# A masked softmax kept transposed: the mask blocks turned by TensorE in bf16 in place of the turned probabilities

## The edit

The softmax is computed on transposed scores: keys on the partitions, queries along the free axis. TensorE no longer turns the probabilities. It turns the 8 mask blocks of a tile instead, from bf16, by a matmul with a bf16 identity, and for blocks that it also has to turn from stored scores it accumulates the mask on top of them in PSUM; for the others VectorE adds the stored scores to the turned mask. The extreme is taken once for each batch instead of each row. The row sums come from a column of ones appended to x_hi, so that the attention matmuls have 258 columns in place of 256. The output of attention has two PSUM banks. x is prepared two tiles at a time from a load of its own, with its low parts made on VectorE; the pipeline starts 14 steps ahead instead of 12.

```diff
-            def transpose_probs(q, loop):
-                until(pe, probs_ready, q + 1, loop, PAIR)
-                for h in range(HALVES):
-                    until(pe, pT_lo_ready, 2 * q - 1 + h, loop, 2 * PAIR)
-                    for c in range(h * PER, (h + 1) * PER):
-                        last = pe.transpose(ps_pT[:, c, :], probs[:, q % 2, c * P:(c + 1) * P], ident[:])
-                    last.then_inc(pT_ready, 1)
             def transpose_scores(q, loop):
-                t = q % TILES
-                if t == TILES - 1:
-                    return
+                c, half = q % TILES, q // TILES % 2
                 until(pe, group_stored, (q // TILES + 1) * GROUPS, loop, 2 * GROUPS)
-                until(pe, low_ready, q, loop, PAIR)
-                for c in range(t + 1, TILES):
-                    last = pe.transpose(ps_sT[:, c * P:(c + 1) * P], scores[:, q // TILES % 2, triangle(c) + t, :], ident[:])
+                until(pe, probs_ready, q, loop, PAIR)
+                until(pe, bits_ready, q + 1, loop, PAIR)
+                for a in range(TILES):
+                    if a < c:
+                        pe.matmul(ps_sT[:, a, :], block_at(half, c, a), ident[:], is_transpose=True, start=True, stop=False)
+                    last = pe.matmul(ps_sT[:, a, :], bits[:, q % BITS_SLOTS, a * P:(a + 1) * P], ident_bits[:], start=(a >= c), stop=True)
                 last.then_inc(sT_ready, 1)
             def attend(q, loop):
...
-                until(pe, o_scaled, q, loop, PAIR)
-                for c in range(TILES):
-                    if c % PER == 0:
-                        until(pe, pT_lo_ready, 2 * q + c // PER + 1, loop, 2 * PAIR)
+                until(pe, o_scaled, q - 1, loop, PAIR)
+                until(pe, pT_lo_ready, q + 1, loop, PAIR)
+                for a in range(TILES):
                     for m, (left, right) in enumerate(((pT_hi, x_hi), (pT_hi, x_lo), (pT_lo, x_hi))):
-                        last = pe.matmul(ps_o[:], left[:, q % 2, c, :], right[:, half, c, :],
-                                         start=(c == 0 and m == 0), stop=(c == TILES - 1 and m == 2))
+                        last = pe.matmul(ps_o[:, q % 2, 0:DS], left[:, q % 2, a, :], right[:, half, a, :],
+                                         start=(a == 0 and m == 0), stop=(a == TILES - 1 and m == 2))
...
+            def raise_pT(q, loop):
+                until(act, probs_ready, q + 1, loop, PAIR)
+                until(act, o_ready, q - 1, loop, PAIR)
+                act.activation(pT_hi[:, q % 2, :, :], probs[:, q % 2, :, :], ACT.Copy).then_inc(pT_hi_ready, 1)
+            def exponentials(q, loop):
+                half, c = q // TILES % 2, q % TILES
+                until(act, neg_max_ready, q // TILES + 1, loop, 2)
+                until(act, masked_ready, q + 1, loop, PAIR)
+                if c > 0:
+                    act.activation(probs[:, q % 2, 0:c, :], ps_sT[:, 0:c, :], ACT.Exp, bias=neg_max[:, half:half + 1], scale=1.0)
+                act.activation(probs[:, q % 2, c:TILES, :], probs[:, q % 2, c:TILES, :], ACT.Exp, bias=neg_max[:, half:half + 1],
+                               scale=1.0).then_inc(probs_ready, 1)
+            def mask_scores(q, loop):
+                c, half = q % TILES, q // TILES % 2
+                until_all(dve, loop, (sT_ready, q + 1, PAIR), (group_stored, (q // TILES + 1) * GROUPS, 2 * GROUPS),
+                          (pT_lo_ready, q - 1, PAIR))
+                dve.tensor_tensor(probs[:, q % 2, c:TILES, :], blocks_of_column(half, c), ps_sT[:, c:TILES, :],
+                                  ALU.add).then_inc(masked_ready, 1)
+            def invert(q, loop):
+                until(dve, o_ready, q + 1, loop, PAIR)
+                dve.reciprocal(inv[:, q % PAIR:q % PAIR + 1], ps_o[:, q % 2, D:D + 1]).then_inc(inv_ready, 1)
```

The split of the scaled x leaves GpSimd (its 128 subtractions at L371 go):

```diff
-            def split_ax(g, loop):
-                until(pool, ax_hi_ready, g + 1, loop, PAIR)
-                pool.tensor_tensor(ax_lo[:, g % TILES, :, :], ax[:, g % 2, :, :], ax_hi[:, g % TILES, :, :].bitcast(F32),
-                                   ALU.subtract).then_inc(ax_lo_ready, 1)
+            def lower_xT(g, loop):
+                half, c = g // TILES % 2, g % TILES
+                until(dve, ax_hi_ready, g // 2 + 1, loop, PAIR // 2)
+                dve.tensor_tensor(xT_lo[:, half, :, c * P:(c + 2) * P], ps_x[:].rearrange("p k t i -> p k (t i)"),
+                                  xT_hi[:, half, :, c * P:(c + 2) * P].bitcast(F32), ALU.subtract)
+                for d in range(DC):
+                    last = dve.scalar_tensor_tensor(out=ax_lo[:, c:c + 2, d, :], in0=ps_x[:, d, :, :], scalar=a_cols[:, d, 0:1],
+                                                    in1=ax_hi[:, c:c + 2, d, :].bitcast(F32), op0=ALU.mult, op1=ALU.subtract)
+                last.then_inc(ax_lo_ready, 1)
```

More of the change, by code:

```diff
@@ L37 @@
 SLOPE = 0.2
+STEEP = 4.0
 EPS = 1e-5
 MASKED = 2.0 ** 80
-SUSPECT = 2.0 ** 78
+SCORE_LIMIT = 2.0 ** 78
+INV_LOW = 2.0 ** -13
+INV_HIGH = 2.0 ** 60
 ROUND = 1.5 * 2.0 ** 23
@@ L56 @@
 SETS = [
[L57 to L64, removed]
+    [(1, 0, 2), (0, 0, 1)],
+    [(2, 0, 3)],
+    [(3, 0, 4)],
+    [(4, 0, 3)],
+    [(4, 3, 2), (5, 0, 3)],
+    [(5, 3, 3), (6, 0, 4)],
+    [(6, 4, 3), (7, 0, 4)],
+    [(7, 4, 4)],
 ]
@@ L67 @@
 GROUPS_BEFORE = [sum(len(s) for s in SETS[:k]) for k in range(len(SETS))]
-GROUPS_TO_ROW = [max(n + 1 for n, g in enumerate(sum(SETS, [])) if any(r == row for r, _, _ in g)) for row in range(8)]
+GROUPS_TO_ROW = [max(n + 1 for n, g in enumerate(sum(SETS, [])) if g[0] == row) for row in range(8)]
+LOADED = 16
+PREP = 14
+SCORES = 12
+ROWS_LOADED = 10
+ADJ_LOADED = 6
+SPLIT = 6
+CONVERTED = 3
 ADJ_SLOTS = 4
+BITS_SLOTS = 4
 APPLIED = [(), (), (), (), (0, 1, 2), (3, 4, 5), (6, 7), ()]
@@ L139, in relation_attention @@
         y = sb("y", [P, 2, TILES, D])
-        lows = sb("lows", [P, PAIR, 2])
-        low = sb("low", [P, PAIR])
-        sums = sb("sums", [P, PAIR])
+        maxes = sb("maxes", [P, 2, GROUPS])
+        column_max = sb("column_max", [P, 1])
+        spread_max = sb("spread_max", [P, P])
+        neg_max = sb("neg_max", [P, 2])
         inv = sb("inv", [P, PAIR])
@@ L166, in relation_attention, with blocks_of_row @@
-        g_alpha = probs[:, 0, :]
+        ps_sT = psum("ps_sT", [P, TILES, P])
+        ps_o = psum("ps_o", [P, 2, BANK])
+        ps_x = psum("ps_x", [P, DC, 2, P])
+        ps_small = psum("ps_small", [P, BANK])
+        even_blocks = leaky[:, 0:TILES * TILES, :].rearrange("p (c a) i -> p c a i", c=TILES)
+        odd_blocks = leaky[:, TILES:TILES * (TILES + 1), :].rearrange("p (a c) i -> p a c i", a=TILES)
+        def blocks_of_row(half, row, column, count):
+            if half == 0:
+                return even_blocks[:, column:column + count, row, :]
+            return odd_blocks[:, row, column:column + count, :]
@@ new lines, in blocks_of_column, with block_at @@
+        def blocks_of_column(half, column):
+            if half == 0:
+                return even_blocks[:, column, column:TILES, :]
+            return odd_blocks[:, column:TILES, column, :]
+        def block_at(half, row, column):
+            return even_blocks[:, column, row, :] if half == 0 else odd_blocks[:, row, column, :]
+        g_x = x_rows[:, 0:TILES, :]
+        g_xT = leaky[:, 0:2 * TILES, :].rearrange("p (k c) i -> p k (c i)", k=DC)
+        g_ax = leaky[:, 2 * TILES:2 * TILES + R * DC, :].rearrange("p (r k) i -> p r k i", r=R)
@@ L304, in at, with load_prep @@
                 return bass.ds(loop * PAIR + index, size) if loop is not None else slice(index, index + size)
-            def step(q, loop):
[L308 to L321, removed]
+            def load_prep(g, loop):
+                pair = g // 2
+                until(sp, xT_ready, pair - 1, loop, PAIR // 2)
+                sp.dma_start(x_prep[:, pair % 2, :, :], x_blocks[:, at(g, loop, 2), :]).then_inc(x_prep_loaded[pair % 2], 16)
@@ new lines, in load_adj, with load_rows @@
+            def load_adj(j, loop):
+                until(sp, bits_ready, j - ADJ_SLOTS + 1, loop, PAIR)
+                sp.dma_start(adj_rows[:, j % ADJ_SLOTS, :], adj_tiles[:, at(j, loop, 1), :].rearrange("p a j -> p (a j)")).then_inc(adj_loaded[j % ADJ_SLOTS], 16)
+            def load_rows(g, loop):
+                until(sp, y_ready, g + 2 - PAIR, loop, PAIR)
+                sp.dma_start(x_rows[:, g % PAIR:g % PAIR + 2, :], x_blocks[:, at(g, loop, 2), :]).then_inc(x_rows_loaded[g % PAIR // 2], 16)
@@ new lines, in store @@
+            def store(first, loop):
+                half, c = first // TILES % 2, first % TILES
+                until(sp, applied, first + HALF_TILES, loop, PAIR)
+                sp.dma_start(out_blocks[:, at(first, loop, HALF_TILES), :], y[:, half, c:c + HALF_TILES, :]).then_inc(out_stored[half], 16)
+            def step(q, loop):
+                if q % 2 == 0 and present(q + LOADED, loop):
+                    load_prep(q + LOADED, loop)
```

(202 more changed lines are left out.)

198 lines of the change are left out of this document (77 added, 121 removed).

## The computation

```python
e_struct = einsum('bid,bjd,rd->bijr', hidden, hidden, a_rel)
e_time = einsum('bijt,rt->bijr', cos(A_interval[..., None] * time_w), t_rel)
e = leaky_relu(e_struct + e_time, negative_slope=0.2)
sel = take_along_axis(e, clip(adj - 1, 0, 4)[..., None], axis=-1)[..., 0]
alpha = softmax(where((adj >= 1) & (adj <= 5), sel, -9e15), axis=-1)
out = layernorm(x + einsum('bij,bjd->bid', alpha, hidden), axis=-1)
```

## Where the time went without the edit

| | |
|---|---|
| time before, median of 3 runs | 840.2 us |
| span of the profiled execution | 838.7 us |
| PE busy | 787.7 us (94%) |
| DVE busy | 709.8 us (85%) |
| POOL busy | 586.5 us (70%) |
| ACT busy | 521.0 us (62%) |
| mean granted TensorE clock | 0.984 |

### One profiled run, no edit

One profiled execution on the slowest core, in us unless ns is written; L12 is line 12 of the kernel. 1 busy time (PEld: TensorE's weight loads), 2 busy tenths in 40 slices (PEclk: granted clock), 3 DMA queues, 4 the chain that ended last, 5 costly groups with the idle time before them and its releaser, 6 DMA issues.

```text
span 838.7 us, 20232 instructions
## 1 busy us (share of the span) xinstructions
PE 787.7 (94%) x5956; PEld 751.1 (90%) x5956; DVE 709.8 (85%) x1944; ACT 521.0 (62%) x1081; POOL 586.5 (70%) x769
## 2 busy tenths in 40 slices
PE   5899999999989999799998999989999899999994
PEld 3699999999979999799997899979998899999994
DVE  4688998999969898598986999779896898989895
ACT  4666666666646756466665666556665566675663
POOL 2767677686856868468694786947768577686853
PEclk9999999999999999999999999999999899999998
DMA  5112334244152532424333343323424135243413
GB/s 188 64 63 92 124 126 156 86 145 159 65 177 67 171 125 98 142 87 151 125 104 136 118 137 109 131 109 125 164 75 170 70 125 176 77 163 139 158 46 101
DMA packets 54312, 101.56 MB, mean 121 GB/s; under 512 B 5072, under 2 KB 37840, under 8 KB 54224
## 3 DMA queue, kind: packets, MB, share of 16 engines
q1 hardware_dynamic: 52496, 100.68, 34.9%
q10 hardware_dynamic: 1728, 0.01, 0.1%
HBM read 83.89 MB, written 16.78 MB: 120 GB/s over the span
## 4 chain that ended last, share of the span: by engine, by line
POOL 48%; issue 32%; PE 8%; DVE 7%; ACT 2%; POOLq 2%; DMA 1%; ACTq 0%; SPq 0%; DVEq 0%
POOL mask L357 14%; POOL y L376 12%; POOL y L382 8%; POOL ax_lo L371 7%; POOL x_hi L364 5%; PE ps_o L845 3%; PE ps_scores L825 2%; POOL x_lo L366 2%; DVE pT_lo L577 1%; DVE probs L588 1%; PE ps_pT L795 1%; DVE probs L595 1%; ACT slope L430 1%; DVE low L604 1%; POOLq L271 1%
## 5 line engine op out<-in xcount | busy, mean ns | idle before, releaser
L845 PE MATMUL ps_o<-x_hi,pT_hi 128*128 128x256 f32 x1024 | 301.3, 294 | 0.7 <-issue 0.7
L845 PE MATMUL ps_o<-x_hi,pT_lo 128*128 128x256 f32 x1024 | 290.8, 284 | 0.0
L845 PE MATMUL ps_o<-x_lo,pT_hi 128*128 128x256 f32 x1024 | 290.7, 284 | 0.0
L441 ACT ACTIVATE probs<-probs,low 128x1024 f32<-128x1024 f32 x128 | 147.6, 1153 | 207.6 <-DVE low L604 192.3
L371 POOL TENSOR_TENSOR ax_lo<-ax,ax_hi 128x256 fp32r<-128x256 f32 x128 | 94.1, 735 | 216.1 <-ACT ax_hi L447 215.2
L845 PEld LDWEIGHTS ps_o<-x_hi,pT_hi 128*128 128x128 f32 x1024 | 197.2, 193 | 1.9 <-issue 1.3
L845 PEld LDWEIGHTS ps_o<-x_lo,pT_hi 128*128 128x128 f32 x1024 | 197.3, 193 | 0.0
L845 PEld LDWEIGHTS ps_o<-x_hi,pT_lo 128*128 128x128 f32 x1024 | 196.7, 192 | 0.0
L614 DVE SCALAR_TENSOR_TENSOR scores<-ps_scores,neg_c,slope 128x384 f32<-128x384 f32 (+2 forms) x176 | 113.7, 654 | 78.4 <-ACT slope L430 78.0
L577 DVE TENSOR_TENSOR pT_lo<-ps_pT,pT_hi 128x512 fp32r<-128x512 f32 x256 | 165.7, 678 | 0.8 <-ACT pT_hi L420 0.8
L420 ACT ACTIVATE pT_hi<-ps_pT 128x512 fp32r<-128x512 f32 x256 | 139.1, 602 | 32.7 <-PE ps_o L845 13.5
(11 more groups left out here) (71 smaller groups left out, 1111.7 us busy)
## 6 DMA issues: line engine op xcount, KB each, us to landing
adj_rows<-in_adj_dram SPq DMA_DIRECT2D x128, 512.0 KB, 4.7
x_rows<-in_x_dram SPq DMA_DIRECT2D x64, 256.0 KB, 2.8
out_dram<-y SPq DMA_DIRECT2D x15, 1024.0 KB, 8.4
out_dram<-y SPq DMA_DIRECT2D x1, 768.0 KB, 3.7
out_dram<-y SPq DMA_DIRECT2D x1, 256.0 KB, 3.7
a_cols<-in_L_gnn_a_rel_dram ACTq DMA_DIRECT2D x2, 2.5 KB, 4.2
w_col<-in_L_gnn_time_w_dram ACTq DMA_DIRECT2D x1, 0.2 KB, 4.5
t_cols<-in_L_gnn_t_rel_dram ACTq DMA_DIRECT2D x1, 1.2 KB, 5.4
```

The source lines that it names most:

```text
L441: act.activation(probs[:, q % 2, :], probs[:, q % 2, :], ACT.Exp, bias=low[:, q % PAIR:q % PAIR + 1], scale=-1.0, accum_out=sums[:, q % PA ...
L845: last = pe.matmul(ps_o[:], left[:, q % 2, c, :], right[:, half, c, :], start=(c == 0 and m == 0), stop=(c == TILES - 1 and m == 2))
```

## Timing with the edit

Run time went up by 6.7%.

The changed kernel took 897.5 us (median of 4 runs, 896.29 to 899.76) against 841.0 us before: 1.067 times as long, 95% interval 1.065 to 1.069. It is 56 us slower where 67 us faster was forecast.

The account below looks back on a forecast made before the run. The prediction took TensorE to bound the kernel: 840.2 - 71 (transposes) + 3 (wider attention matmuls) + 3 (start) = 775 us, less 1 to 3 us for row-extreme waits. It forecast 773 us, between 748 and 802 us.

Parts of the forecast that it names:

- The time follows what TensorE is given to do; the other engines don't come to bind: Whole kernel: TensorE, busy 787.7 of 838.7 us, sets the time; VectorE falls to near 620 us, GpSimd loses one subtraction per tile.
- Removing 1024 f32 transposes for 1024 bf16 ones saves 71 us: TensorE's turns: probabilities at 135 ns each, 138.2 us, go; mask blocks at 65 ns each, 67 us, come.
- The bf16 part of the sum: TensorE's added turns of mask blocks: estimated at 65 ns each, a little over half of 120 ns, hence 67 us.
- 258 columns for 256 cost 3 us: 3072 attention matmuls on TensorE: two more columns each, 1% of 369 us, about 3 us back.
- A start 3 us longer: Pipeline start: two steps earlier, and the first batch needs its maximum before any exponential; 3 us more.
- The chain of the softmax, named as the way to the slower side at 865 us: Exponential before next tile's turns, inversion after attention: 0.7 us in each of 128 steps, 90 us back; slower given 0.04.
- 1 to 3 us off for waits on the row extreme that go: TensorE's waits on the row extreme in the softmax disappear, taking 1 to 3 us off the 775 us sum.

## Looking back

### Why the prediction was wrong

**Main cause.** The change splits x only six tiles ahead where it was eight. With six, GpSimd's split of a batch's last tile stands behind an addition that needs the output of the attention just done, so attention to the next batch's first tile waits: 52.5 us in 15 waits (in the last of them, 6.8 us, GpSimd had no pause and was itself behind), and about 26 us more because TensorE's clock dropped to its 1.2 GHz level in them (0.50 granted) and after 14 of them the 24 matmuls took 4.4 to 5.5 us in place of 3.1. With the split put back to eight tiles ahead and nothing else touched, the changed kernel took 823.2 us in place of 897.5: the whole loss of 56 us, and 18 more. With seven tiles ahead, where the last split just precedes that addition, it took 830.1 us. Six tiles ahead in the kernel before made that one 118 us slower; so short a lead is costly there too, but through a subtraction in GpSimd's program that waited 2.1 us in each step for ScalarE, and not through the addition.

**"The time follows what TensorE is given to do; the other engines don't come to bind": this step failed.** It was argued from totals: VectorE and GpSimd lose work, hence they can't bind. VectorE did fall to 597 us and GpSimd to 448.5, and both made TensorE wait all the same, since each runs its own list in order. GpSimd lay idle for 3.1 to 6.2 us ahead of the addition that kept it from the one split that TensorE wanted; only in the last batch was it without a pause. The constant `SPLIT = 6` stood in the whole diff, beside the old call with `q + TILES`, and I passed over it; what was needed was to list, for each wait of the first attention of a batch, what stands ahead of its release on the other engine.

**Removing 1024 f32 transposes for 1024 bf16 ones saves 71 us: right in direction, too large.** I divided busy time by count and took 135 ns for one f32 transpose. The timeline of before has eight in 1.03 us with the last 0.28 us long, so they start (1.03 - 0.28) / 7 = 107 ns apart; a run of eight bf16 turns took 0.61 us with the last 0.22 long, 56 ns apart. That is 51 to 52 ns saved on each, 53 us. TensorE's busy time agrees: 739.2 us in the kernel with x split eight tiles ahead against 787.7 before, 48.5 less with the 2 us of added columns in it. The bf16 part of the sum, an estimate of 65 ns, was near. By the Trainium skill ("TensorE: Matmul & The Clock Gate", "Wait — 56ns, not 53.3ns?") back-to-back matmuls of 128 columns start 55.6 ns apart at full clock; the 56 ns of this trace agree.

**258 columns for 256 cost 3 us.** About right: the 24 matmuls of a tile took 3.13 us in place of 3.11, 2 to 3 us over 128 tiles.

**A start 3 us longer: too small.** The first attention matmul began at 55.4 us, 44.9 before: 10.5 us (10.2 and 12.7 us in the traces of the two kernels with eight tiles ahead, with and without the tests). TensorE's turns of x now wait for VectorE to be done with the single PSUM place (4.5 us at the second turn alone), where the kernel before alternated between two places in its first steps. No run tested that reading.

**The chain of the softmax, named as the way to the slower side at 865 us: that chain did cost, but not in each step.** Five small instructions a batch, which test inverses and maxima against limits, delay masking and so the exponential. The kernel before had two such instructions a batch in this place. With the split eight tiles ahead and without the tests the kernel took 801.4 us, 21.7 less than with them. They did not cause the loss: it goes with them in place.

**1 to 3 us off for waits on the row extreme that go: nothing came off.** Before, TensorE waited 27.9 us for the softmax chain (18.6 for the row extreme, 9.3 for the exponential). With the split eight tiles ahead and without the tests it waited 29.8 us ahead of its turns of scores, 24.6 of them for the exponential (3.4 us lie before the first attention).

**The sum, redone.** 841.9 - 53 (turns) + 2 (columns) + 10.5 (start) is 801.4, and the kernel with the split eight tiles ahead and without the tests measured 801.4. That the two agree so closely is luck: with the start of that kernel's own trace, 12.7 us longer than before, the sum is 2 us higher, and the waits just named aren't in it. The tests, 21.7, and the late split, 74.3, are differences between measured runs; added, they lead back to 897.5.

### What to carry to other kernels

When engines run ahead of each other by fixed numbers of steps, those distances are part of the change. For each, write down what stands ahead of the producer in its own program, and ask whether any of it waits for the consumer's last result or for another result of the same step; an engine busy for 50% of the time held up one that was busy for 86%. Cost a pipelined matmul by the distance of starts in the timeline, not by busy time over count. And when a stall is removed from TensorE, count the slow matmuls behind it too: here they were a third of its price (26 of 78 us).

### What the runs showed of the hardware that was not expected

A single element per partition took VectorE 1.09 us. It is the fourth of the five instructions that test against limits (`L660`, 128x1): it ran for 147 ns at the shortest and 1084 ns in the median of 16. In the timeline of the changed kernel one ran from 513.23 to 514.32 us, and GpSimd's conversion of the mask (`L370`, 1.04 us) from 513.26 to 514.30. In 13 of the 16 cases it ended with such a conversion; the three others, of 0.15 to 0.36 us, had none beside them. The Trainium skill ("SBUF — State Buffer", "SBUF: two separate sides") says that VectorE with two SBUF inputs and a reading GpSimd share one pair of ports, and that one of them blocks for the whole of the other's instruction. This instruction has two SBUF inputs, and its time agrees with that; no run here moved the conversion to test it.
